# Stationaries of a relative-position attention built for two tiles per GpSimd operation, and values matmuls in two bursts

### Which function is being tuned?

```python
def _L0_attn_ref(x, Wq, bq, Wk, bk, Wv, bv, Wo, bo, rel_emb):   # 16 heads of 8
    B, L, _ = x.shape
    ...
    q = split_heads(lin(x, Wq, bq))
    k = split_heads(lin(x, Wk, bk))
    v = split_heads(lin(x, Wv, bv))
    r = jnp.arange(L)
    idx = r[None, :] - r[:, None] + (MAX_LEN - 1)
    rel = rel_emb[idx]
    qk = jnp.einsum('bhld,bhrd->bhlr', q, k) / np.sqrt(HEAD_DIM)
    qk = qk + jnp.einsum('bhld,lrd->bhlr', q, rel)
    att = jax.nn.softmax(qk, axis=-1)
    out = jnp.einsum('bhlr,bhrd->bhld', att, v)
    out = out.transpose(0, 2, 1, 3).reshape(B, L, D_MODEL)
    return lin(out, Wo, bo)
```

### What does the change do?

Tiles of even number keep keys parts on rows 0 to 63 and relative parts on rows 64 to 127; for tiles of odd number it is the other way round. A stationary buffer now holds two tiles, the second one on the other partition half, so that one GpSimd operation of 128 partitions builds the keys stationaries of both, and one the relative ones. To make that possible, keys and relative windows are loaded into both halves, and the queries are loaded in two layouts, each with a copy shifted by one query. The values matmuls go in two parts, after tiles 5 and 13. Stationary buffers still cover eight tiles.

```diff
--- before.py
+++ after.py
@@ -46,9 +46,9 @@
 RING = 3
 NPAIR = 3
 BANKS = 2 * NPAIR
-NS = 8
+NS = 4
 AHEAD = 2
-VAT = (7, 9, 11, 13)
+VAT = (5, 13)
 XT = 14
 
 
@@ -929,9 +929,11 @@
         maskp = sb(c, "mask_query", [P, A8])
         sel = sb(c, "sum_select", [P, P])
         KT = [sb(c, f"keys{s}", [P, 2, L]) for s in range(RING)]
-        QS = [sb(c, f"queries{s}", [P, 2, A8, NQ]) for s in range(RING)]
+        QA = [sb(c, f"queries_by_head{s}", [P, 2, A8, NQ]) for s in range(RING)]
+        QB = [sb(c, f"queries_by_row{s}", [P, 2, A8, NQ]) for s in range(RING)]
         VT = [sb(c, f"values{s}", [P, L]) for s in range(RING)]
-        SQ = [sb(c, f"stat{s}", [P, 2, A8, A8]) for s in range(NS)]
+        SK = [sb(c, f"stat_keys{s}", [P, 2, A8, A8]) for s in range(NS)]
+        SR = [sb(c, f"stat_rel{s}", [P, 2, A8, A8]) for s in range(NS)]
         nmx = [sb(c, f"neg_max{s}", [P, 2]) for s in range(NPAIR)]
         Pr = [sb(c, f"probs{s}", [P, 2, L]) for s in range(NPAIR)]
         PT = [sb(c, f"probs_T{s}", [P, KEYS32, GT, 4, A8]) for s in range(2)]
@@ -950,16 +952,17 @@
                            "wexp", "pv", "recip", "spread", "recip_out", "out"))
         s_ot = S("out_st")
         s_in = [S(f"qkv_in{s}") for s in range(RING)]
-        NIN = 16 * (A8 + 3)
+        NIN = 16 * (2 * A8 + 5)
+        NCN = 16 * (2 * A8 + 3)
         block = c.enter_context(nc.Block())
 
         @block.sync
         def _(sp):
             for a in range(A8):
 
-                p0 = 64 + a * HD
                 off = L - 1 - (NQ - 1) - NQ * a
-                sp.dma_start(R[p0:p0 + HD, :], T["relT"][:, off:off + RELW]).then_inc(s_cn, 16)
+                for p0 in (a * HD, 64 + a * HD):
+                    sp.dma_start(R[p0:p0 + HD, :], T["relT"][:, off:off + RELW]).then_inc(s_cn, 16)
             for dst, src in ((mask, "maska"), (maskp, "maskp"), (sel, "sumsel")):
                 sp.dma_start(dst[:], T[src]).then_inc(s_cn, 16)
 
@@ -970,12 +973,17 @@
                 def halves(at):
                     return rec[b, :, at:at + L].rearrange("(c p) n -> p c n", c=2)
 
-                sp.dma_start(KT[q][0:64, :, :], halves(L)).then_inc(s_in[q], 16)
-                sp.dma_start(QS[q][0:64, :, :, :].rearrange("p c a t -> p c (a t)"), halves(0)).then_inc(s_in[q], 16)
+                for p0 in (0, 64):
+                    sp.dma_start(KT[q][p0:p0 + 64, :, :], halves(L)).then_inc(s_in[q], 16)
+                qa = QA[q][:].rearrange("p c a t -> p c (a t)")
+                sp.dma_start(qa[0:64], halves(0)).then_inc(s_in[q], 16)
+                sp.dma_start(qa[64:128, :, 0:L - 1], halves(0)[:, :, 1:L]).then_inc(s_in[q], 16)
                 for a in range(A8):
-                    p0 = 64 + a * HD
+                    p0 = a * HD
                     src = rec[b, :, a * NQ:(a + 1) * NQ].rearrange("(h d) t -> d h t", d=HD)
-                    sp.dma_start(QS[q][p0:p0 + HD, :, :, :].rearrange("p c h t -> p (c h) t"), src).then_inc(s_in[q], 16)
+                    qb = QB[q][:].rearrange("p c h t -> p (c h) t")
+                    sp.dma_start(qb[64 + p0:64 + p0 + HD], src).then_inc(s_in[q], 16)
+                    sp.dma_start(qb[p0:p0 + HD, :, 0:NQ - 1], src[:, :, 1:NQ]).then_inc(s_in[q], 16)
                 sp.dma_start(VT[q][:], rec[b, :, 2 * L:3 * L]).then_inc(s_in[q], 16)
 
             for b in range(RING):
@@ -987,19 +995,18 @@
                 sp.wait_ge(s_ot, 16 * b)
                 if b + 2 < B:
                     sp.wait_ge(s_sc, b * NQ)
-                    sp.wait_ge(s_ex, 2 * b * NQ)
+                    sp.wait_ge(s_ex, b * NQ)
                     sp.wait_ge(s_we, 4 * b)
                     load(b + 2)
 
         @block.gpsimd
         def _(pool):
-            pool.wait_ge(s_cn, 16 * (A8 + 3))
-            mh = mask[0:64, :].unsqueeze(2).broadcast_to([64, A8, A8]).unsqueeze(1).broadcast_to([64, 2, A8, A8])
-            ma = mask[64:128, :].unsqueeze(1).broadcast_to([64, A8, A8]).unsqueeze(1).broadcast_to([64, 2, A8, A8])
+            pool.wait_ge(s_cn, NCN)
+            mk = mask[:].unsqueeze(2).broadcast_to([P, A8, A8]).unsqueeze(1).broadcast_to([P, 2, A8, A8])
+            mr = mask[:].unsqueeze(1).broadcast_to([P, A8, A8]).unsqueeze(1).broadcast_to([P, 2, A8, A8])
             mq = maskp[:].unsqueeze(1).broadcast_to([P, GT, A8])
 
-            def spread(G, built):
-                pool.wait_ge(s_ex, 2 * built)
+            def spread(G):
                 pool.wait_ge(s_rr, G + 1)
                 wait(pool, (s_pv, G))
                 nc.gpsimd.tensor_tensor(X[:], rr[:, G % 2, :].unsqueeze(2).broadcast_to([P, GT, A8]), mq, ALU.mult
@@ -1008,23 +1015,22 @@
             for b in range(B):
                 q = b % RING
                 pool.wait_ge(s_in[q], NIN * (b // RING + 1))
-                for t in range(NQ):
-                    n = b * NQ + t
-                    if n >= NS:
-                        pool.wait_ge(s_sc, n - NS + 1)
-                    qk = QS[q][0:64, :, :, t].unsqueeze(2).broadcast_to([64, 2, A8, A8])
-                    nc.gpsimd.tensor_tensor(SQ[n % NS][0:64], qk, mh, ALU.mult).then_inc(s_ex, 1)
-                    qr = QS[q][64:128, :, :, t].unsqueeze(3).broadcast_to([64, 2, A8, A8])
-                    nc.gpsimd.tensor_tensor(SQ[n % NS][64:128], qr, ma, ALU.mult).then_inc(s_ex, 1)
-                    G = n // GT - 1
+                for t in range(0, NQ, 2):
+                    u = (b * NQ + t) // 2
+                    if u >= NS:
+                        pool.wait_ge(s_sc, 2 * (u - NS) + 2)
+                    qk = QA[q][:, :, :, t].unsqueeze(2).broadcast_to([P, 2, A8, A8])
+                    nc.gpsimd.tensor_tensor(SK[u % NS][:], qk, mk, ALU.mult).then_inc(s_ex, 1)
+                    qr = QB[q][:, :, :, t].unsqueeze(3).broadcast_to([P, 2, A8, A8])
+                    nc.gpsimd.tensor_tensor(SR[u % NS][:], qr, mr, ALU.mult).then_inc(s_ex, 1)
+                    G = (b * NQ + t) // GT - 1
                     if t % GT == XT and G >= 0:
-                        spread(G, n + 1)
-                        pool.wait_ge(s_x, G + 1)
-            spread(B * NG - 1, B * NQ)
+                        spread(G)
+            spread(B * NG - 1)
 
         @block.tensor
         def _(pe):
-            pe.wait_ge(s_cn, 16 * (A8 + 3))
+            pe.wait_ge(s_cn, NCN)
 
             def values(G, part):
 
@@ -1050,10 +1056,11 @@
                 if h == 0:
                     if n % NQ == 0:
                         pe.wait_ge(s_in[q], NIN * (b // RING + 1))
-                    pe.wait_ge(s_ex, 2 * (n + 1))
+                    pe.wait_ge(s_ex, 2 * (n // 2) + 1)
                     wait(pe, (s_p, n - BANKS + 1))
                 out = psS[n // 2 % NPAIR][64 * h:64 * h + 64, n % 2, :]
-                m = nc.tensor.matmul(out, SQ[n % NS][0:64, h, :, :].rearrange("p h a -> p (h a)"), KT[q][0:64, h, :],
+                p = slice(64 * (n % 2), 64 * (n % 2) + 64)
+                m = nc.tensor.matmul(out, SK[n // 2 % NS][p, h, :, :].rearrange("p h a -> p (h a)"), KT[q][p, h, :],
                                      start=True, stop=False)
                 if h == 1:
                     m.then_inc(s_qk, 1)
@@ -1063,9 +1070,11 @@
                 w0 = NQ - 1 - n % NQ
                 if h == 0:
                     pe.wait_ge(s_qk, n + 1)
+                    pe.wait_ge(s_ex, 2 * (n // 2) + 2)
                 out = psS[n // 2 % NPAIR][64 * h:64 * h + 64, n % 2, :]
-                m = nc.tensor.matmul(out, SQ[n % NS][64:128, h, :, :].rearrange("p h a -> p (h a)"),
-                                     R[64:128, w0:w0 + L], start=False, stop=True)
+                p = slice(64 - 64 * (n % 2), 128 - 64 * (n % 2))
+                m = nc.tensor.matmul(out, SR[n // 2 % NS][p, h, :, :].rearrange("p h a -> p (h a)"),
+                                     R[p, w0:w0 + L], start=False, stop=True)
                 if h == 1:
                     m.then_inc(s_sc, 1)
```

### What does the profiler show before the change?

How to read it: one execution, slowest core, us unless ns; L and a number is a source line. 1 busy time by engine, 2 the same in 40 slices (tenths; PEclk the granted TensorE clock), 3 DMA queues, 4 the chain that set the end, 5 groups by cost and what they waited for, 6 DMA issues and landing times. The chain is left out here.

```text
span 2734.7 us, 65402 instructions
## 1 busy us (share of the span) xinstructions
PE 2166.3 (79%) x22352; PEld 1269.1 (46%) x22353; DVE 1927.8 (70%) x3462; ACT 1267.8 (46%) x3000; POOL 1636.5 (60%) x3032
## 2 busy tenths in 40 slices
PE   3652599967699999999999999999995777089991
PEld 2432599952233333333333333333332544089991
DVE  3442466658588888888889888888884445256666
ACT  2321355534455555555555555555552222055550
POOL 1776466642466666766667666677661376646651
PEclk8665799989899999999999999999996566589996
DMA  4111222236300000001010001100002111222226
GB/s 140 42 40 40 69 71 72 67 99 219 74 2 21 21 21 21 6 18 21 21 21 7 16 21 21 21 14 9 6 6 104 38 59 39 56 64 71 72 66 194
DMA packets 144157, 136.04 MB, mean 50 GB/s; under 512 B 35573, under 2 KB 119798, under 8 KB 143414
## 3 DMA queue, kind: packets, MB, share of 16 engines
q1 hardware_dynamic: 125062, 94.93, 12.9%
q0 software_dynamic: 18432, 37.93, 4.3%
q10 hardware_dynamic: 432, 0.07, 0.0%
HBM read 71.88 MB, written 60.98 MB: 49 GB/s over the span
## 5 line engine op out<-in xcount | busy, mean ns | idle before, releaser
L1056 PE MATMUL ps_scores<-keys,stat 64*64 64x512 f32 x4096 | 988.4, 600 | 124.2 <-ACT probs L1141 100.2
L1067 PE MATMUL ps_scores<-rel_windows,stat 64*64 64x512 f32 x4096 | 987.9, 601 | 0.0
L1141 ACT ACTIVATE probs<-ps_scores,neg_max 128x512 f32<-128x512 f32 x1024 | 695.5, 683 | 585.5 <-DVE neg_max L1115 584.3
L1115 DVE TENSOR_REDUCE neg_max<-ps_scores 128x2 f32<-128x1024 f32 x512 | 616.6, 1204 | 163.9 <-PE ps_scores L1067 163.1
L1016 POOL TENSOR_TENSOR stat<-queries,mask_block 64x128 f32<-64x128 f32 x1024 | 479.1, 468 | 354.1 <-PE ps_scores L1067 276.4
L1096 DVE STREAM_TRANSPOSE probs_T<-probs 128x1024 f32<-128x1024 f32 x512 | 629.7, 1230 | 5.3 <-ACT probs L1141 5.3
L1056 PEld LDWEIGHTS ps_scores<-keys,stat 64*64 64x64 f32 x4096 | 265.9, 132 | 662.0 <-POOL stat L1018 259.6
L1018 POOL TENSOR_TENSOR stat<-queries,mask_block 64x128 f32<-64x128 f32 x1024 | 437.6, 427 | 76.8
L1038 PEld LDWEIGHTS ps_out<-probs_T,values_diag 128*32 128x32 f32 x8192 | 210.6, 110 | 210.1 <-issue 204.5
L1038 PE MATMUL ps_out<-probs_T,values_diag 128*32 128x128 f32 x8192 | 279.0, 278 | 4.3 <-DVE probs_T L1096 4.3
L1067 PEld LDWEIGHTS ps_scores<-rel_windows,stat 64*64 64x64 f32 x4096 | 250.3, 132 | 1.0 <-issue 0.6
(11 more groups left out here) (247 smaller groups left out, 3246.2 us busy)
## 6 DMA issues: line engine op xcount, KB each, us to landing
qkv_record<-f1c_rec SPq DMA_DIRECT2D x16, 768.0 KB, 3.8
f1x_Xs<-dispatched SPq DMA_DIRECT2D x72, 129.0 KB
f2x_Xs<-dispatched SPq DMA_DIRECT2D x72, 129.0 KB
f1c_Y<-expert_out SPq DMA_DIRECT2D x32, 256.0 KB, 4.3
f2c_Y<-expert_out SPq DMA_DIRECT2D x32, 256.0 KB, 3.9
keys<-qkv_record SPq DMA_DIRECT2D x16, 256.0 KB
queries<-qkv_record SPq DMA_DIRECT2D x16, 256.0 KB
queries<-qkv_record SPq DMA_DIRECT2D x128, 32.0 KB
```

Source lines behind the costliest of these rows:

```text
L1056: m = nc.tensor.matmul(out, SQ[n % NS][0:64, h, :, :].rearrange("p h a -> p (h a)"), KT[q][0:64, h, :], start=True, stop=False)
L1067: m = nc.tensor.matmul(out, SQ[n % NS][64:128, h, :, :].rearrange("p h a -> p (h a)"), R[64:128, w0:w0 + L], start=False, stop=True)
L1115: nc.vector.reduce_max(nmx[U % NPAIR][:], psS[U % NPAIR][:], AX, negate=True).then_inc(s_mx, 1)
L1141: nc.scalar.activation(Pr[s][:, n % 2, :], psS[s][:, n % 2, :], ACT.Exp, bias=nmx[s][:, n % 2:n % 2 + 1], accum_out=rs[:, G % 2, tt:tt + 1 ...
```

### How fast was the old version?

| what | value |
|---|---|
| time, median of 3 (lowest, highest) | 2729.97 us (2727.72, 2733.0) |
| profiled execution: its own time, its span | 2736.56 us, 2734.7 us |
| attention stage: first score matmul | 711.5 us |
| 1000 to 1500 us: busy PE / DVE / ACT / POOL | 463.15 / 444.14 / 288.39 / 346.70 us |
| same stretch: DVE idle before the maxima | 54.4 us, ended by PE's relative parts for 54.2 |
| same stretch: PE idle before keys parts | 36.9 us, ended by ACT's probabilities for 36.4 |
| maxima of the same place in two groups (1200.40 and 1221.42 us) | 21.02 us apart |

### Did it help?

Change in run time: +2.4%.

The changed kernel takes 2797.23 us (median of 8 runs, 2790.96 to 2802.44) against 2729.99 us of the kernel before (8 runs, 2725.39 to 2735.2): ratio 1.0244, 95% interval 1.023 to 1.0258. It is 67 us slower. The profiled executions span 2796.1 and 2734.7 us, 61.4 us apart.

A forecast was written before the change was run, and what follows sets the result against it. PE and DVE were taken to limit attention in turn, GpSimd neither. 2730 + 18 (long values bursts) + 7 (first loads) = 2755, shaded to 2752 us, range 2736 to 2768.

The forecast's parts named there:

- halved GpSimd builds: Attention stage: about 0.9 us less GpSimd work per tile takes nothing off the path, because GpSimd waits for PE; 0 us.
- two long values parts per group: Attention groups: two bursts of 2.14 us replace four of 1.12, 21.31 us a group against 21.03; +18 us over 64 groups.
- start, with the first batch's own wait for its copies: Before the first tile: eight more windows (3.1 us) and ten more batch 0 loads (4.3) add 7 us, once.
- Its rule for PE: Attention stage: PE starts a pair 1.77 us plus any burst after the last, not before the exponentials free its bank.
- far enough ahead to hide it: Rival, between bursts: PE over 0.36 us ahead, DVE starved only 0.9, group 20.7, about 2717 us; faster given 0.17.
- The sum: PE and DVE followed through a 16-tile group: four bursts give 21.03 us, two of 2.14 after tiles 5 and 13 give 21.31.

### Why the forecast had the direction and not the size

The forecast was 2752 us, 22 us slower than before; measured were 2797 us, 67 us slower. The main cause is that PE, in every batch, reaches the first values part before ACT has written the last copy of values_diag, and stands 2.35 us for it. In the profiled executions the loss is 61.4 us, and it is made up roughly so:

| part | forecast | measured | shown by |
|---|---|---|---|
| halved GpSimd builds | 0 | 0 | with two parts and one semaphore: ordinary groups 21.13 with halved builds, 21.12 with the old ones |
| first values part of a batch waits for the last values_diag copy, with the low clock behind five of these waits | none | 35 us | copies two tiles earlier: stage 34.8 us shorter |
| second semaphore on the relative matmul | none | about 16 us | ordinary groups 21.37 with it, 21.13 without |
| two long values parts per group | 18 us | about 6 us | old builds: 21.02 with four parts, 21.12 with two |
| start, with the first batch's own wait for its copies | 7 us | 5.5 us | first group closes at 762.3 instead of 756.9 us |

The measured parts are not independent. With the second semaphore taken out alone, the stretch from the first to the last group did not get shorter (1381.9 against 1382.2 us), as the late groups grew by what the ordinary ones gained; and the kernel before with nothing changed but its values parts, two after tiles 5 and 13, and so without the second semaphore, lost as much (1383.2 us, where it has 1325.7).

**The main cause is the place of the first values part.** Before, PE reached it after tile 7 of a group, 0.5 us after ACT had written the last of the four values_diag copies of the batch. The change has it after tile 5, and in every batch PE stands 2.35 us for that copy, in order, with the scores of the next pair behind it and DVE behind those. With the copies two tiles earlier and nothing else changed in the changed kernel, one group in four fell from 24.1 or 25.5 us to 22.29, and the stretch from the first to the last group from 1382.2 to 1347.4 us. Of these 35 us some 27 are the fifteen waits at 1.8 us each, and some 7 the 1.4 us that five of them cost beyond that. The forecast followed an ordinary group only, and multiplied it by 64. Its rule for PE let a values part begin as soon as the pair before it was done, and gave it no producer to wait for; values_diag, which is written once per batch, was not asked for. One group in four is not ordinary: that is the step that failed, and it was missing, not mis-sized.

**Behind the wait the clock can be low as well.** In five of the fifteen batches, every third one, some 266 us apart, the group took about 25.5 us instead of 24.1. In these five the time from the first values matmul to the next scores was 3.26 to 3.37 us, in the other ten 1.88 or 1.89. The windows of one of the five (PE clock is the column behind the busy times of the engines, as a share of 2.4 GHz):

```profile
core 0: us, PE busy (x) PEld busy (x) DVE busy (x) ACT busy (x) POOL busy (x), PEclk, DMA share, GB/s
...
1008.00:1010.00 2.00, 0.00 (x0) 0.00 (x0) 1.71 (x2) 1.93 (x5) 0.66 (x2) 0.92 1.01 249
1010.00:1012.00 2.00, 1.97 (x40) 2.00 (x44) 0.52 (x1) 1.36 (x4) 0.00 (x0) 0.50 0.94 181
1012.00:1014.00 2.00, 2.00 (x40) 1.53 (x36) 0.00 (x0) 0.00 (x0) 0.00 (x0) 0.73 0.63 133
```

After the 2.35 us without a matmul PE was granted 0.50, that is 1.2 GHz, and 0.73 on average in the next two microseconds; the 64 values records took 3.42 us instead of 1.95. The lowest windows of 2 us of the five read 0.50, 0.50, 0.54, 0.55 and 0.50. In another batch the same wait left the clock at full:

```profile
1098.00:1100.00 2.00, 0.29 (x12) 0.32 (x16) 1.71 (x2) 1.92 (x5) 0.33 (x1) 1.00 1.02 232
1100.00:1102.00 2.00, 2.00 (x67) 1.60 (x60) 0.19 (x1) 1.03 (x4) 0.00 (x0) 1.00 0.85 166
```

With the copies two tiles earlier, and so no wait, no group took more than 22.4 us. In the changed kernel with one semaphore fewer, and in the kernel before with two parts, PE waited 2.47 us in each of the fifteen batches, the time to the next scores was 2.68 to 3.55 us, and all fifteen late groups took 25.3 us or more. So 0.12 us more of waiting went with the slower group in all thirty. But the length of the wait does not decide it alone: in the kernel before with two parts the first batch's wait, which lies ahead of these fifteen, was 2.47 us too, and the clock stayed at 1.00, with the next scores 1.88 us later:

```profile
777.33 1.96 PE L1038 MATMUL ps_out<-probs_T,values_diag 128*32 128x128 f32 x64 [2.47 <-ACT values_diag L1154]
779.21 0.64 PE L1056 MATMUL ps_scores<-keys,stat 64*64 64x512 f32 x1
```

Why five of the waits of 2.35 us were followed by the low clock and ten were not stays open. Under "HAM oscillation — how this bites in real kernels" the page "TensorE: Matmul & The Clock Gate" of the Trainium skill describes matmuls that start cold again behind each wait, there a wait for DMA. With waits for ACT this trace agrees in five batches of fifteen and not in the other ten.

**The second semaphore.** The forecast priced the relative matmul's new wait at nothing, because the stationary is long built when it is asked for. It is built in time, and the wait still costs: after nearly every wait of PE for a score bank the relative matmul starts 0.12 us or more behind the keys matmul instead of 0.01, the pair of tiles ends that much later, and when a values part comes next DVE is starved 0.12 us more, twice a group with two parts, once with four. Taking the wait away gave 21.13 us an ordinary group instead of 21.37, though the whole stretch kept its length; adding one that never has to last to the kernel before gave 21.14 instead of 21.02, and 8 us more for the stretch. The swapped contraction halves cost nothing beside it: 21.13 us with them, 21.12 without. The page "Perfetto Trace Analysis" of the Trainium skill, under "Identifying Dependency Chains", says that extra semaphore instructions may be put ahead of an instruction that waits on several engines. Such an instruction ahead of the relative matmul may be what costs here, but the profile lists no semaphore instructions: the runs show the price and not the form.

**The long parts.** The forecast followed PE and DVE from pair to pair of an ordinary group and came to 21.31 us with two long parts. It was right in kind: behind a long part DVE is idle at once, 1.13 and 1.64 us in the changed kernel where 1.2 and 1.7 were forecast, and PE never got far enough ahead to hide it. The sum took a part of 64 records for 2.14 us including the switch; in the kernel before with two parts the last scores started at 1263.49 and the next at 1265.95, which leaves 2.03 us after 0.43 us of matmuls. With 2.03 instead of 2.14 the sum gives 21.31 - 2 x 0.11 = 21.09 us, and 21.12 was measured, without the second semaphore. So the 21.31 that stood so near the changed kernel's 21.37 was luck: a small term too large, and a missing one that happened to fill it. The same holds for parts after tiles 7 and 13, where the sum said 21.45 and the run 21.46.

**The start.** The forecast added 7 us for the doubled loads of the first batch. The additional transfers were issued nearly as forecast (the last of the first batch 7.9 us later), but the first build came 4.4 us later, not 7 (710.38 before, 714.83 after); the brackets are GpSimd's idle time:

```profile
695.08 5.82 SPq L965 DMA_DIRECT2D rel_windows<-in_relT  x16
...
714.83 0.48 POOL L1023 TENSOR_TENSOR stat_keys<-queries_by_head,mask_block 128x128 f32<-128x128 f32 x1 [31.95 <-DMA values<-qkv_record]
```

The sixteen windows took 5.82 us to issue, 0.36 each, and the landing of the last transfers, 6.2 us behind the last issue of batch 0 before, was only 2.7 us behind it now. The first group closed 5.5 us later, which holds this and the first batch's wait of 2.35 us; the two were not told apart.

### What carries over to other kernels?

When work is moved on an engine's queue, list every producer that it waits for, and look at each in the iteration where that producer is latest, not in the ordinary one; here a margin of 0.5 us, in one group of four, hid what cost 35 us once it was gone. A wait that never has to last was not free on PE, which here starts several small matmuls together; joined to a wait that the keys part already has, it cost the ordinary group nothing. But a gain on the way to a wait for something else is given back there, so the largest wait comes first. And relieving an engine that itself waits for the bottleneck (GpSimd here, 276 us of idle time ended by PE) pays nothing, while what comes with it is paid in full.

### What did the hardware show that was not expected?

- A second, already satisfied semaphore on the relative matmul delayed it by 0.12 or 0.13 us after most waits for a bank (226 of 249 in the changed kernel, 176 of 211 in the kernel before with it), and by 0.15 to 0.31 us after nearly all others.
- Idle times of PE of 2.35 us (one of them 2.18) were followed by a group of 24.1 us in ten batches and of 25.5 us in five; the granted clock fell to 0.50 to 0.55 in windows of 2 us behind the five, and stayed at 1.00 behind the one of the ten that is shown.
- Idle times of 2.47 us were followed by the longer group in all fifteen batches, in two different kernels, but in one of them the first batch's was not followed by a low clock. So in the changed kernel a gain of 0.24 us in each ordinary group, with which that wait was 0.12 us longer, was given back: 1382.2 and 1381.9 us for the whole stretch.
